# Narrow attention's norm applied by ScalarE, and the ternary stage's first two norms beside the turning of its weights

## The diff under test

In narrow attention the application of the norm moves from VectorE to ScalarE, as `Identity(rstd * x + offset)`; GpSimd makes `offset = -mean * rstd` in one more operation. In the ternary stage the norms, turns and parts of tiles 0 and 1 (`EARLY`) are made among the copies of the turned weights, and the pipeline's own stages skip these two tiles; mean, variance and root have two places, and the turned x two banks. The diff, without the declarations:

```diff
@@ -535,13 +537,19 @@
                     wait(act, o_made, u.n)
                     act.copy(cxt[:, 0], t_ps[:, 256:512].rearrange("p (k n) -> p k n", k=DK)).then_inc(cxt_hi, 1)
 
+                def layer_norm_apply(u):
+                    act.wait_ge(offset_made, u.n + 1)
+                    wait(act, xnt_made, u.n)
+                    act.activation(xn[:], xt[:, u.m, :], ACT.Identity, bias=offset[:, u.m % 2, :],
+                                   scale=rstd[:, u.m % 2, :]).then_inc(xn_made, 1)
+
                 def x_high(u):
                     act.wait_ge(xnt_made, u.n + 1)
                     wait(act, q_made, u.n)
                     act.copy(xnt[:, 0], vx_ps[:, 256:512].rearrange("p (k n) -> p k n", k=DK)).then_inc(xnt_hi, 1)
 
                 act.preload_act_table_set("natural_log_exp_and_others")
-                pipeline(act, TILES, PER, [(6, cx_high), (2, square), (2, spread_values), (5, copy_probs(0)),
+                pipeline(act, TILES, PER, [(6, cx_high), (1, layer_norm_apply), (2, square), (2, spread_values), (5, copy_probs(0)),
                                            (2, root_seed), (1, x_high), (5, copy_probs(1)), (4, exps), (3, copy_qk)],
                          LEAD)
                 act.wait_ge(tables_in, 16)
@@ -618,12 +626,6 @@
                     stand(dve, passed)
                     dve.bn_aggr(meanvar[:, u.m % 2, :], stats[:]).then_inc(meanvar_made, 1)
 
-                def layer_norm_apply(u):
-                    dve.wait_ge(rstd_made, u.n + 1)
-                    wait(dve, xnt_made, u.n)
-                    dve.tensor_scalar(xn[:], xt[:, u.m, :], meanvar[:, u.m % 2, 0:1], rstd[:, u.m % 2, :], ALU.subtract,
-                                      ALU.mult).then_inc(xn_made, 1)
-
                 def x_low(u):
                     dve.wait_ge(xnt_hi, u.n + 1)
                     dve.tensor_tensor(xnt[:, 1], vx_ps[:, 256:512].rearrange("p (k n) -> p k n", k=DK),
@@ -634,7 +636,7 @@
                     dve.wait_ge(xbo_made, u.n + 1)
                     dve.tensor_tensor(xres[:, u.m, :], t_ps[:, 0:DIM], xbo[:], ALU.add).then_inc(res_made, 1)
 
-                pipeline(dve, TILES, PER, [(6, cx_low), (0, layer_norm), (0, layer_norm_join), (1, layer_norm_apply),
+                pipeline(dve, TILES, PER, [(6, cx_low), (0, layer_norm), (0, layer_norm_join),
                                            (2, sum_squares), (4, maxima), (4, shift), (6, add_residual),
                                            (2, newton_square), (2, newton_step), (2, newton_end), (2, normalise),
                                            (1, x_low), (4, sum_probs), (4, invert_sums)], LEAD)
@@ -660,10 +662,15 @@
                 def layer_norm_root(u):
                     pool.wait_ge(meanvar_made, u.n + 1)
                     wait(pool, rstd_made, u.n)
+                    wait(pool, xn_made, u.n - 1)
                     stand(pool, passed)
                     pool.tensor_scalar(vareps[:], meanvar[:, u.m % 2, 1:2], 1e-5, None, ALU.add).then_inc(vareps_made, 1)
                     pool.wait_ge(vareps_made, u.n + 1)
                     pool.tensor_tensor(rstd[:, u.m % 2, :], vareps[:], minus_half[:], ALU.pow).then_inc(rstd_made, 1)
+                    pool.wait_ge(rstd_made, u.n + 1)
+                    stand(pool, passed)
+                    pool.tensor_scalar(offset[:, u.m % 2, :], meanvar[:, u.m % 2, 0:1], rstd[:, u.m % 2, :], -1.0, ALU.mult,
+                                       ALU.mult).then_inc(offset_made, 1)
 
                 def split_ctx(u):
                     pool.wait_ge(ct_in[u.m], 16 * (u.j + 1))
@@ -2021,7 +2028,7 @@
 
         h_ps = [bank(f"h_ps{i}", [P, BANK]) for i in range(NB)]
         ht_ps = [bank(f"ht_ps{i}", [P, BANK]) for i in range(NB)]
-        xt_ps = bank("xt_ps", [P, DK, P])
+        xt_ps = [bank(f"xt_ps{i}", [P, DK, P]) for i in range(2)]
         o_ps = [bank(f"o_ps{i}", [P, DIM]) for i in range(2)]
 
 
@@ -2050,6 +2057,15 @@
         msq = sb("msq", [P, 1])
         rnorm = sb("rnorm", [P, 2])
         ht = sb("ht", [P, 2, 2, NH, P], FR)
+
+        EARLY = 2
+
+        def later(stage):
+
+            def run(u):
+                if not isinstance(u.j, int) or u.n >= EARLY:
+                    stage(u)
+            return run
 
         x_in_t, xres_in, stored = ([sem(f"{n}{i}") for i in range(2)] for n in ("x_in_t", "xres_in", "stored"))
         (stats_made, meanvar_made, vareps_made, rstd_made, xn_made, xnt_made, xnt_hi, xnt_lo, h_made, relu_made,
@@ -2120,17 +2136,19 @@
 
                 def turn_x(u):
                     pe.wait_ge(xn_made, u.n + 1)
-                    wait(pe, xnt_lo, u.n)
+                    wait(pe, xnt_lo, u.n - 1)
                     for k in range(DK):
-                        mm = pe.transpose(xt_ps[:, k, :], xn[:, u.m, k * P:(k + 1) * P], ident[:])
+                        mm = pe.transpose(xt_ps[u.m][:, k, :], xn[:, u.m, k * P:(k + 1) * P], ident[:])
                     mm.then_inc(xnt_made, 1)
 
                 def turn_first():
                     pe.wait_ge(turned_out[0], TURNS // 2)
                     pe.wait_ge(turned_out[1], TURNS // 2)
 
+                for n in range(EARLY):
+                    turn_x(Unit(n, n, 0))
                 turn_first()
-                pipeline(pe, TILES, 2, [(2, hidden), (1, turn_x), (4, output), (3, turn_h)], 3)
+                pipeline(pe, TILES, 2, [(2, hidden), (1, later(turn_x)), (4, output), (3, turn_h)], 3)
 
             @block.scalar
             def _(act):
@@ -2160,9 +2178,11 @@
                 def x_high(u):
                     act.wait_ge(xnt_made, u.n + 1)
                     wait(act, h_made, (u.n - 1) * NB)
-                    act.copy(xnt[:, u.m, 0], xt_ps[:]).then_inc(xnt_hi, 1)
-
-                pipeline(act, TILES, 2, [(2, rectify), (1, x_high), (3, sum_squares), (3, h_high)], 3)
+                    act.copy(xnt[:, u.m, 0], xt_ps[u.m][:]).then_inc(xnt_hi, 1)
+
+                for n in range(EARLY):
+                    x_high(Unit(n, n, 0))
+                pipeline(act, TILES, 2, [(2, rectify), (1, later(x_high)), (3, sum_squares), (3, h_high)], 3)
 
             @block.vector
             def _(dve):
@@ -2175,21 +2195,22 @@
 
                 def layer_norm(u):
                     dve.wait_ge(x_in_t[u.m], 16 * (u.j + 1))
+                    wait(dve, meanvar_made, u.n)
                     dve.bn_stats(stats[:], xt[:, u.m, :]).then_inc(stats_made, 1)
-                    wait(dve, xn_made, u.n)
+                    wait(dve, xn_made, u.n - 1)
                     dve.wait_ge(stats_made, u.n + 1)
                     stand(dve, passed)
-                    dve.bn_aggr(meanvar[:], stats[:]).then_inc(meanvar_made, 1)
+                    dve.bn_aggr(meanvar[:, u.m, :], stats[:]).then_inc(meanvar_made, 1)
 
                 def layer_norm_apply(u):
                     dve.wait_ge(rstd_made, u.n + 1)
                     wait(dve, xnt_made, u.n - 1)
-                    dve.tensor_scalar(xn[:, u.m, :], xt[:, u.m, :], meanvar[:, 0:1], rstd[:], ALU.subtract,
+                    dve.tensor_scalar(xn[:, u.m, :], xt[:, u.m, :], meanvar[:, u.m, 0:1], rstd[:, u.m, :], ALU.subtract,
                                       ALU.mult).then_inc(xn_made, 1)
 
                 def x_low(u):
                     dve.wait_ge(xnt_hi, u.n + 1)
-                    dve.tensor_tensor(xnt[:, u.m, 1], xt_ps[:], f32(xnt[:, u.m, 0]), ALU.subtract).then_inc(xnt_lo, 1)
+                    dve.tensor_tensor(xnt[:, u.m, 1], xt_ps[u.m][:], f32(xnt[:, u.m, 0]), ALU.subtract).then_inc(xnt_lo, 1)
 
                 def add_residual(u):
                     dve.wait_ge(o_made, u.n + 1)
@@ -2204,8 +2225,16 @@
                             dve.wait_ge(turned_made, n + 1)
                             dve.tensor_copy(dst, banks[n % 4][:]).then_inc(turned_out[1], 1)
 
-                turned_low(0, TURNS)
-                pipeline(dve, TILES, 2, [(0, layer_norm), (1, x_low), (0, layer_norm_apply), (4, add_residual),
+                turned_low(0, 2)
+                for n in range(EARLY):
+                    layer_norm(Unit(n, n, 0))
+                turned_low(2, 4)
+                for n in range(EARLY):
+                    layer_norm_apply(Unit(n, n, 0))
+                turned_low(4, TURNS)
+                for n in range(EARLY):
+                    x_low(Unit(n, n, 0))
+                pipeline(dve, TILES, 2, [(0, later(layer_norm)), (1, later(x_low)), (0, later(layer_norm_apply)), (4, add_residual),
                                          (3, h_low)], 3)
 
             @block.gpsimd
@@ -2227,10 +2256,11 @@
 
                 def layer_norm_root(u):
                     pool.wait_ge(meanvar_made, u.n + 1)
+                    wait(pool, rstd_made, u.n)
                     stand(pool, passed)
-                    pool.tensor_scalar(vareps[:], meanvar[:, 1:2], 1e-5, None, ALU.add).then_inc(vareps_made, 1)
```

(9 more changed lines are left out.)

## What the kernel has to compute

```python
x = x + _L0_xattn_ref(_layernorm(x, axis=-1), ctx_1024, ...)   # narrow: 16 heads of 16
x = x + _L0_ffn_ref(_layernorm(x, axis=-1), ...)               # 8 experts, top 2
x = x + _L1_xattn_ref(_layernorm(x, axis=-1), ctx_1024, ...)   # wide: 16 heads of 128
x = x + _L1_ffn_ref(_layernorm(x, axis=-1), ...)               # ternary weights

def _L1_ffn_ref(x, W_fc, W_proj):
    w1 = _ternary_weight(W_fc, GROUP)
    h = jnp.einsum('bsd,hd->bsh', x, w1)
    h = jnp.square(jax.nn.relu(h))
    hn = _rms_norm(h)
    w2 = _ternary_weight(W_proj, GROUP)
    return jnp.einsum('bsh,dh->bsd', hn, w2)
```

## Baseline

| | before |
|---|---|
| median of 3 runs | 909.38 us |
| the profiled execution | 914.48 us |
| its span in the trace | 912.7 us |
| TensorE busy | 768.2 us (84%) |
| VectorE busy | 644.4 us (71%) |
| ScalarE busy | 515.6 us (56%) |
| GpSimd busy | 491.7 us (54%) |
| granted TensorE clock, mean | 0.91 |

### Its profile

How to read it: one execution, slowest core, us unless ns; L and a number is a source line. 1 busy time by engine, 2 the same in 40 slices (tenths; PEclk the granted TensorE clock), 3 DMA queues, 4 the chain that set the end, 5 groups by cost and what they waited for, 6 DMA issues and landing times. The chain is left out here.

```text
span 912.7 us, 21860 instructions
## 1 busy us (share of the span) xinstructions
PE 768.2 (84%) x6612; PEld 651.6 (71%) x6612; DVE 644.4 (71%) x1503; ACT 515.6 (56%) x1172; POOL 491.7 (54%) x730
## 2 busy tenths in 40 slices
PE   1687787538599996499999999999999999759997
PEld 1566666438387885378888888888888888657886
DVE  5489998537656773477887787878887777427884
ACT  2477777327368773156565555656555565316664
POOL 6157776540167793465555655555565643116654
PEclk9689999555589998599999999999999999878999
DMA  3721111068122332201011111111101100011221
GB/s 102 187 63 57 47 52 32 22 205 345 36 73 94 105 103 65 80 27 44 28 35 37 43 38 43 37 43 43 31 30 37 43 25 19 6 29 59 69 75 52
DMA packets 59296, 58.50 MB, mean 64 GB/s; under 512 B 14458, under 2 KB 55806, under 8 KB 58466
## 3 DMA queue, kind: packets, MB, share of 16 engines
q1 hardware_dynamic: 55826, 48.42, 16.7%
q0 software_dynamic: 3408, 9.31, 3.6%
HBM read 42.11 MB, written 15.60 MB: 63 GB/s over the span
## 5 line engine op out<-in xcount | busy, mean ns | idle before, releaser
L1942 POOL TENSOR_TENSOR w_rnorm<-w_ssq,minus_half 128x4 f32<-128x4 f32 x128 | 129.4, 1021 | 16.9 <-DVE w_ssq L1843 15.3
L1935 POOL TENSOR_TENSOR w_pn<-w_probs,w_rsums 128x256 f32<-128x256 f32 x64 | 39.3, 615 | 171.1 <-DVE w_rsums L1851 171.1
L1762 PE MATMUL w_o_ps<-w_weights,e_weights 128*128 128x256 f32 x768 | 109.4, 293 | 1.4 <-DVE e_weights L1867 1.4
L1713 PE MATMUL w_q_ps<-w_weights,w_xnt 128*128 128x512 f32 x384 | 103.3, 405 | 0.1
L1843 DVE TENSOR_REDUCE w_ssq<-w_squares 128x4 f32<-128x516 f32 x128 | 87.7, 688 | 19.1 <-ACT w_squares L1790 16.7
L1762 PEld LDWEIGHTS w_o_ps<-w_weights,e_weights 128*128 128x128 f32 x768 | 97.9, 194 | 1.6 <-DVE e_weights L1867 1.6
L1811 ACT CAST e_weights<-w_y_ps 128x512 fp32r<-128x512 f32 x64 | 37.7, 589 | 90.8 <-PE w_y_ps L1751 90.7
L1713 PEld LDWEIGHTS w_q_ps<-w_weights,w_xnt 128*128 128x128 f32 x384 | 72.6, 192 | 21.0 <-DVE w_qn L1859 3.7
L1867 DVE TENSOR_TENSOR e_weights<-w_y_ps,e_weights 128x512 fp32r<-128x512 f32 x64 | 44.1, 690 | 39.6 <-ACT e_weights L1811 39.1
L1706 PE MATMUL w_k_ps<-w_weights,w_cts 128*128 128x512 f32 x192 | 63.0, 437 | 4.8 <-DVE w_kn L1859 3.7
L1444 POOL DMA_INDIRECT e_xb<-normed_scratch,e_source x39 | 38.4, 984 | 47.6 <-DVE e_source L1328 35.6
(11 more groups left out here) (264 smaller groups left out, 2045.9 us busy)
## 6 DMA issues: line engine op xcount, KB each, us to landing
rows_scratch<-e_yb SPq DMA_DIRECT2D x39, 128.0 KB
n_xt<-in_x_dram SPq DMA_DIRECT2D x16, 128.0 KB, 2.7
n_xres<-in_x_dram SPq DMA_DIRECT2D x16, 128.0 KB, 2.1
x_scratch<-n_xres SPq DMA_DIRECT2D x16, 128.0 KB, 1.7
w_weights_raw<-in_w_wo_dram SPq DMA_DIRECT2D x1, 2048.0 KB, 13.8
w_weights_raw<-in_w_wq_dram SPq DMA_DIRECT2D x1, 2048.0 KB, 13.5
normed_scratch<-ternary SPq DMA_DIRECT2D x4, 512.0 KB, 12.7
w_xt<-x_scratch SPq DMA_DIRECT2D x16, 128.0 KB, 2.1
```

What stands on the lines that cost most here:

```text
L1713: mm = pe.matmul(q_ps[:], xnt[:, a, k, :], wq[:, b, k, cols], start=(a + b + k == 0), stop=(b == 1 and k == DK - 1))
L1762: mm = pe.matmul(o_ps[:, 0:DIM], y[:, a, h, :], w.product(b, q * QUAD + h), start=(q + h + a + b == 0), stop=(q == NQ - 1 and h == QUAD - ...
L1942: pool.tensor_tensor(rnorm[:, i, :], ssq[:, i, :], minus_half[:].to_broadcast([P, QUAD]), ALU.pow).then_inc(rnorm_made, 1)
```

## A guess before measuring

The prediction took narrow attention's loop to be bound by VectorE, with TensorE's scores close behind, and the ternary start by its norms and turns. 4.1 + 4.0 + 1.0 = 9.1 us off 909.4 gave 900.3 us, range 895 to 907.

## Measured

Change in run time: -1.2%.

| | before | after |
|---|---|---|
| median | 909.96 us (4 runs, 908.92 to 915.5) | 898.69 us (4 runs, 897.77 to 899.16) |
| ratio after / before | | 0.9878, 95% interval 0.9845 to 0.991 |
| the profiled execution | 914.48 us | 897.77 us |
| its span in the trace | 912.7 us | 896.1 us |
| TensorE / VectorE busy | 768.2 / 644.4 us | 755.3 / 634.8 us |

The ratio makes 11.1 us (8.2 to 14.1). The two spans differ by 16.6 us, because the profiled execution of before was a long one of its kind, so the traces must not be subtracted blindly.

The account below looks back on a forecast made before the run.

Parts of the forecast that it names:

- only 0.34 us of a tile's 0.92 come off: Narrow attention's steady tile: maxima could start at 102.35 instead of 102.69; the rest of the norm's 0.92 us becomes waiting for scores.
- 12 such tiles, for 4.1 us: Narrow attention: about 12 tiles run in the steady rhythm, each 0.34 us shorter, 4.1 us in all.
- ScalarE takes it in its idle time: Narrow attention: ScalarE applies the norm just before its squares, in 0.4 to 0.5 us, where it idles 0.87 us.
- The slower kernel that was feared: Narrow attention: ScalarE's 0.5 us delays all 16 tiles, 8 us lost against 4 won, 913 us; slower by over 1%: 0.05.
- GpSimd's extra operation: Narrow attention: GpSimd's extra small operation was claimed to fall in idle time; no size was given.
- the first hidden matmul 2.6 us earlier: Ternary stage's start: with two turns, a copy and a subtraction left, it starts near 815.2 instead of 817.86, saving 2.6 us.
- the second tile without its gap of 1.4 us: Ternary stage's start: the second tile's hidden matmuls follow the first's directly, saving the 1.4 us between 821.64 and 823.05.
- 4.0 us by structure: Ternary stage: the earlier first matmul and the removed gap save 4.0 us for good, as every later tile is shifted.
- an even chance of up to 3 us more: First hidden matmuls of the ternary stage: TensorE's clock may stay up over a shorter idle stretch; 1 us counted as likeliest.
- the 5.0 us forecast for this stage: Ternary stage: 4.0 us from the earlier start and removed gap, plus 1.0 us for the clock.
- The 9.1 us that were forecast: Whole kernel: 4.1 us from narrow attention, 4.0 from the ternary start and 1.0 from the clock, off 909.4 us.

## Looking back

### Why the prediction came true, and which of its steps did not

**The time.** 900.3 us was forecast, 895 to 907 the range, and the change brought 898.69 us against 909.96, 11.1 us off (8.2 to 14.1). The main cause is two shorter paths of about the same size: in narrow attention a steady tile takes 8.11 instead of 8.46 us, and the ternary stage begins its matmuls earlier, worth 3.5 us in the traces of two kernels, without and with that part of the change, that both ran 32 extra turns of a weight block first and so started the stage at full clock (2.4 GHz). With the narrow part alone the kernel took 903.63 us (6.0 off), with the ternary part alone 903.92 (4.7 off), and 10.7 together.

**Narrow attention: with the norm gone from VectorE, its maxima would wait for TensorE's scores, so that only 0.34 us of a tile's 0.92 come off.** Right in size, and right in mechanism but by a narrow margin. In the trace after, seven of eleven steady maxima stand 0.16 or 0.17 us idle until the scores end. The other four come straight behind VectorE's sum of squares, which in the tile looked at ends only 0.06 us ahead of the scores and can't start before ScalarE's squares. So the rest of the 0.92 us did not all turn into a wait for the scores, as was forecast: two arrivals next in line are all but tied. Ten tiles got 3.5 us shorter, 0.35 each, and with the narrow part alone 3.6. The forecast took 12 such tiles, for 4.1 us.

**Why the application took 0.92 us at all** the prediction left aside. It was work of 0.32 to 0.41 us, and the rest was standing until GpSimd had ended its 128x768 multiplication of the probabilities. In nine steady tiles before, the norm started 0.71 to 1.19 us after that multiplication, took 0.92 to 0.44 us, and ended 1.62 to 1.64 us after its start each time. When the same instruction was moved to the front of VectorE's step, it took 0.32 us when it started ahead of that multiplication and 1.48 us when it started 0.15 us after it. With it in front, eight of ten steady steps lasted 8.11 to 8.20 us, the pace of the change, and the one with the late start 9.50 us (one more took 8.47). The Trainium skill, "SBUF — State Buffer", section "Who interferes with whom", says that `tensor_scalar` in its two-port mode and GpSimd take turns at a port pair, and that the second to issue stands until the first has ended; the trace agrees, with these 0.32 and 1.48 us. So the pace was held by an exclusive wait, and moving the work to ScalarE removed the wait with it. It was not needed for the pace, but it is safe where the other order is not: the kernel with the norm in front took 907.02 us, 1.2 us off with an interval that includes zero, against 6.0 us off with ScalarE.

**ScalarE takes it in its idle time.** Right in effect: it fits, and the squares start 1.94 us behind the projection's first matmul, where it was 1.97. The size was off: 0.65 us and not the estimated 0.4 to 0.5. The slower kernel that was feared, 913 us with this work on the loop of every tile, did not come. Of the 0.87 us of idle little is left, so ScalarE has no second such gift to take at this place. GpSimd's extra operation, forecast to fall in idle time, did: it takes 0.27 us, and GpSimd still stands 0.63 us before its next multiplication (1.54 before).

**The ternary stage: the first hidden matmul 2.6 us earlier, the second tile without its gap of 1.4 us, 4.0 us by structure, for good.** Mis-sized in its parts. In the two kernels with 32 extra turns the first hidden matmul came 1.56 us earlier and not 2.6. The forecast left the last copy of turned weights where it was, but the norms now delay it: it ends 6.3 us after the first turn instead of 4.4, and TensorE stands 0.70 us for a copy before its last turns. The second tile did follow without a gap, but the third then waited: ScalarE idled 2.00 us until GpSimd had squared the first tile. What lasts to the end is 3.5 us, not 4.0, and this includes what the clock gave. Two traces that start the stage at 1.2 GHz and whose clock rose 3.0 us after the first turn in both, the one after and one of the kernel before with 20 extra turns in TensorE's idle stretch, differ by as much: 99.2 against 102.8 us.

**The clock: an even chance of up to 3 us more, if it stays up over the shorter idle stretch.** The event was right: in the trace after and in the pair with 32 turns ahead the clock stays at full through the first hidden matmuls with the change (16 in 4.04 us), and falls without it (8 in 3.78 us). The worth was not: in that pair the faster matmuls are part of the 3.5 us and no addition to it. By the timeline it is the wait for GpSimd's squares that sets the pace behind them; how the 3.5 us split between the shorter way and the faster matmuls no run shows. So by the traces the 5.0 us forecast for this stage, 4.0 and 1.0, was too much. The 6.9 us that the traces of before and after show in this stage are no proof of more. In before the clock rose 6.1 us after the stage's start; in a kernel with 20 turns added behind the weights it rose after 3.0 us, though nothing was changed up to there, and that stage was 3.3 us shorter in the trace while the kernel's time moved by only 0.8 us. The Trainium skill, "TensorE: Matmul & The Clock Gate", section "What's actually happening", calls the monitor behind the clock free-running, so that it is not set to the kernel's start; by that rule the moment of a rise differs from run to run, and the traces agree in kind, with 6.1 and 3.0 us behind the same start. The section puts the spread at 500 ns either way; here the two lie 3.1 us apart, and the measurement decides.

**What stays open.** The stretches that repeat from trace to trace give 3.5 + 3.5 = 7.0 us, and the timed ratio 11.1 (8.2 to 14.1). The 9.1 us that were forecast lie between the two, so that the total came out as near as it did is in part luck. The narrow part alone was timed above its trace's 3.6 us, at 6.0 (3.8 to 8.3). The ternary part was timed at 4.7 us (2.8 to 6.7) on its own, but at 2.4 us (about 0.4 to 3.9) between the two kernels with 32 extra turns. One more steady step or two and the filling of the pipeline may hold some of the rest, but the filling varies by up to 3.2 us between traces of the same code. Nor does any trace show the changed ternary stage with a late rise of the clock, so what the change is worth in such an execution is not known. No run here settles it.

### What to carry to other kernels

Before an operation is moved, look for what stands next behind it: the most that its removal can give a loop is the distance to the next arrival (0.47 us less a hand-over), not its own length (0.92 us). When one instruction has two lengths in a trace, 0.32 and 1.48 us, look at what the other engine that shares its port was doing when it started; moving it ahead of that operation can remove the wait without another engine. It is fragile, though: here one start in ten steps that came 0.15 us too late cost 1.4 us, and the whole kernel gained 1.2 us (not clear of zero) where the move to ScalarE gained 6.0. And where a stage starts after an idle stretch, compare kernels from a point at which the clock is alike, since a clock that rises 3.1 us earlier, for no reason in the code, looks just like a gain.

### What the runs showed of the hardware beyond what was expected

VectorE's `tensor_scalar` on 128x256 in SBUF took 0.32 us when it started first and up to 1.48 us when it started behind GpSimd's multiplication of 128x768. In the ternary stage it stands the same way and still does: its median there is 1.98 us in after, beside squarings of 1.89 us.

```profile
820.71 1.89 POOL L2246 TENSOR_TENSOR f_h<-f_relu 128x1024 f32<-128x1024 f32 x1
820.77 1.98 DVE L2208 TENSOR_SCALAR f_xn<-f_xt,f_meanvar,f_rstd 128x256 f32<-128x256 f32 x1 [0.82 <-POOL f_rstd L2263]
```

Those are two neighbouring rows of the timeline of after: started 0.06 us behind the squaring, the norm ends 0.15 us after it. ScalarE's `Identity` on the same 128x256, with scale and bias read per partition, took 0.65 us, against 0.37 to 0.40 for its casts of 128x256 out of PSUM.
